# A recurrent attention layer with projections in split precision: what is split, what adds, and in which order

## The chip, the cores and the metric

The kernel runs on one core of a Trainium2 chip. The metric is the device time of one execution in microseconds (us), as the median of several runs. TensorE multiplies matrices into PSUM, VectorE and ScalarE work element by element and read PSUM, GpSimd can't read PSUM, SyncE issues transfers. Each engine works through its own instructions in their order; semaphores order the engines against each other.

## The reference, cut to what matters

x has 8 batches of 1024 tokens with 512 channels. The first half of the reference is attention with a recurrence along the tokens, over all of x; the second is a feed-forward layer in effect over the first 2048 tokens, which the change leaves alone.

```python
h = layernorm(x) * (1 + ca) + sa
xx = h shifted by one token
k = (h * mix_k + xx * (1 - mix_k)) @ Wk.T      # v and r alike, with mix_v, Wv and mix_r, Wr
sr = sigmoid(r)
for each token:                                # w = -exp(decay), u = time_first, per channel
    q = max(pp, u + k); e1 = exp(pp - q); e2 = exp(u + k - q)
    y = (e1 * aa + e2 * v) / (e1 * bb + e2)    # aa: numerator state, bb: denominator state
    q2 = max(pp + w, k); e1 = exp(pp + w - q2); e2 = exp(k - q2)
    aa, bb, pp = e1 * aa + e2 * v, e1 * bb + e2, q2
x = x + ga * ((sr * y) @ Wo.T)                 # ga: one gate per batch and channel
```

## The kernel before

**Tiles and steps.** The attention half goes through 16 steps s of 512 tokens (two per batch, h = 0 and 1). Within a step the 512 output channels are two pairs p of 128-channel tiles; a pair is counted as u = 2s + p, and its data are 128 partitions x 1024 (2 tiles x 512 tokens). Tokens lie along the free dimension, so that the recurrence is three scans of VectorE per tile: the running maximum (L734), the denominator state (L745) and the numerator state (L757).

**A step's work, before the recurrence.** x is loaded (L207), its statistics are taken (L662 to L676), ScalarE normalises it (L313), TensorE transposes it into the PSUM tile misc (L496), ScalarE modulates it into hT (L319). Each of the inputs of k, v and r is then a mix of hT and hT shifted by a token: a product on ScalarE (L332) and a sum on VectorE (L701). For k and v (SPLIT = 2, L46) the mix is split into a leading part, rounded by ScalarE (L349), and a rest, by a subtraction on VectorE (L711); the weights are split once at the start. The projection (L509) then takes three matmuls in a fast format per product: leading x leading, leading weight x rest, rest of the weight x leading. The projection of r takes one matmul in whole fp32 per product, which the profile records as two. Each of k, v and r has its own PSUM tile of two banks for one pair, `proj[m]`.

**The recurrence.** ScalarE copies k and v from PSUM into SBUF (L358) and takes r (L369: a clamp and an Exp). VectorE runs the maximum on k and makes kp, k less the maximum (L727). ScalarE makes from kp the weights of the state (L379: four clamps, two Exps) and of the output (L395). VectorE then runs the denominator scan (L740), multiplies the weights by v (L748, L760), runs the numerator scan (L753), adds the state to the output's numerator and denominator (L776, L766), multiplies the denominator by 1 + exp(-r) (L770), ScalarE inverts it by Ln and Exp (L408, L412), and VectorE multiplies (L781).

**The output.** Once per batch VectorE multiplies Wo by the batch's gate (L789). TensorE projects (L532) into misc, four rows of 128 tokens, two at a time; VectorE adds x, which SyncE loaded into xres (L797), and SyncE stores the step's 1 MB (L216).

**Order.** It is written out by hand for each engine in a function batch (L243, L447, L614, L878), the same body for every batch, with a loop over the middle batches. In an iteration s the engines work on pairs 2s and 2s+1, on the inputs of step s+1, on statistics of step s+2 and on the output of step s-1. The semaphores that the change touches: kp_ready (kp is made), mixlo_ready (a rest is made), e2v_ready and n2_ready (products with v), full_den_ready, res_ready (an output row is done), in_psum (a projection is done).

Of the kernel before, what the change touches and what calls it, by code (L numbers as in the profile page):

```python
# [19 lines left out]
P = 128  # L20
F32 = mybir.dt.float32
F32R = mybir.dt.float32r
# [13 lines left out]
ST = 512  # L36
# [9 lines left out]
SPLIT = 2  # L46
# [3 lines left out]
def attention(nc, io, per, scratch, out):  # L50
# [6 lines left out]
    with ExitStack() as ctx:  # L57
# [21 lines left out]
        k_bufs = sb("k_bufs", [P, 2, 2, ST])  # L79
        kb, kp = k_bufs[:, 0], k_bufs[:, 1]  # L80
        vb = sb("vb", [P, 2, 2, ST])
        r_bufs = sb("r_bufs", [P, 2, 2, ST])
        er = r_bufs[:, 0]
        wo_ga = sb("wo_ga", [P, CT, C])
        state_bufs = sb("state_bufs", [P, 2, 2, ST])
        e1, ha = state_bufs[:, 0], state_bufs[:, 1]
        gw = sb("out_weight", [P, 2, ST])
# [7 lines left out]
        w_raw = [t[:].rearrange("p a b c -> p (a b) c") for t in (k_bufs, vb, r_bufs)] + [wo_ga[:]]  # L95
        wmod1 = whole[:].rearrange("p m c t -> p (m c t)").rearrange("p (k n) -> p k n", k=CT)
# [3 lines left out]
        gate_rows, gate_abs = wo_ga[0:B, 0:2, :], wo_ga[0:B, 2:4, :]  # L100
# [48 lines left out]
        xres_loaded = sem("xres_loaded")  # L149
        gate_loaded = sem("gate_loaded")  # L150
        out_stored = sem("out_stored")
# [15 lines left out]
        k_ready = sem("k_ready")  # L167
        v_ready = sem("v_ready")
# [15 lines left out]
        den_ready = sem("den_ready")  # L184
# [3 lines left out]
        num_ready = sem("num_ready")  # L188
        y_ready = sem("y_ready")
        o_in_psum = sem("o_in_psum")  # L190
        wo_ready = sem("wo_ready")
# [3 lines left out]
        out_rows = out.rearrange("(s t p) c -> s p t c", t=TT_, p=P)  # L195
        block = ctx.enter_context(nc.Block())
# [9 lines left out]
        def _(sp):  # L206
# [9 lines left out]
            def residual(step, wait_stored):  # L216

                if wait_stored:
                    sp.wait_ge(out_stored, step * 16)
                sp.dma_start(xres[:], x_rows[bass.ds(step, 1)].rearrange("o p t c -> (o p) t c")  # L220
                             ).then_inc(xres_loaded, 16)
                sp.wait_ge(res_ready, step * 4 + 4)
                sp.dma_start(out_rows[bass.ds(step, 1)].rearrange("o p t c -> (o p) t c"), xres[:]
                             ).then_inc(out_stored, 16)
# [18 lines left out]
            def batch(b, first, left):  # L243

                for h in range(2):
# [19 lines left out]
                    if not (first and h == 0):  # L265
                        residual(s - 1, not first)
# [7 lines left out]
            step = STEPS - 1  # L274
            sp.wait_ge(out_stored, step * 16)
            sp.dma_start(xres[:], x_rows[step]).then_inc(xres_loaded, 16)
            for t in range(TT_):
                sp.wait_ge(res_ready, step * 4 + t + 1)
                sp.dma_start(out_rows[step, :, t], xres[:, t]).then_inc(out_stored, 16)
            sp.wait_ge(out_stored, (step + TT_) * 16)  # L280

        @block.gpsimd
        def _(pool):
# [8 lines left out]
                               pattern=[[-1, P]], channel_multiplier=1).then_inc(ident_ready, 1)  # L292

        @block.scalar
        def _(act):
# [36 lines left out]
            def mixprods(s, m, cs, old):  # L332

                if m == 0 and old:

                    act.wait_ge(mixlo_ready, s * 2 * SPLIT - 2)
                if m == 1 and old:

                    act.wait_ge(in_psum[2], s * 2)
                if m == 2:  # L340

                    act.wait_ge(mixlo_ready, s * 2 * SPLIT + 4)
# [6 lines left out]
            def mix_leading(s, m, old):  # L349

                if old:

                    act.wait_ge(in_psum[m], s * 2)
# [4 lines left out]
            def evacuate_kv(u, q, m, old):  # L358
                act.wait_ge(in_psum[m], u + 1)
                if old and m == 0:  # L360

                    act.wait_ge(kp_ready, u)
# [1029 lines left out]
```

## Time and profile before

| | |
|---|---|
| median of 3 runs | 1646.84 us (1646.61 to 1646.99) |
| profiled execution: its time, its span | 1645.78 us, 1644.0 us |
| busy in the span: TensorE, VectorE, ScalarE, GpSimd | 1580.9, 1076.0, 917.8, 8.3 us |
| instructions: TensorE, VectorE, ScalarE | 6085, 1409, 1251 |
| DMA | 93.62 MB, mean 57 GB/s |
| TensorE clock, mean granted | 0.989 of full speed |

A row's busy time adds up its records, and those of TensorE overlap, since it is a pipeline; so the distance from one start to the next tells its speed, and the recorded length doesn't. On VectorE and ScalarE, too, the end of one record lies a little over the start of the next. Idle time of an engine is told with what ended it. In the page's picture of the span in 40 slices, TensorE is 90% or more busy in all but a few slices, VectorE is so up to about 900 us and at 20 to 40% after that, where the feed-forward half runs.

### The profile page before, as it was taken

What the parts mean: (1) busy time and instruction counts of PE and PEld (TensorE: products, weight loads), DVE (VectorE), ACT (ScalarE), POOL (GpSimd) and SP (SyncE); (2) the same over time, 40 slices, a digit from 0 to 9 for tenths busy, and PEclk for the clock granted to TensorE, in tenths of its full rate; (3) what the DMA queues carried; (4) which work ended last, traced back from release to release, by engine and by line L of the source; (5) the groups of instructions that cost most, each with busy time, mean ns of one, the idle gap of its engine ahead of it and who ended that gap; (6) DMA issues with size and microseconds to landing.
All of it is one profiled execution on the core that took longest, in us unless ns stands there. A gap on an engine that the chain in (4) does not pass through costs nothing. (4 is left out here: it accounts for less than half of the span.)

```text
span 1644.0 us, 17248 instructions
## 1 busy us (share of the span) xinstructions
PE 1580.9 (96%) x6085; PEld 1113.7 (68%) x6085; DVE 1076.0 (65%) x1409; ACT 917.8 (56%) x1251; POOL 8.3 (1%) x14
## 2 busy tenths in 40 slices
PE   5989999999999999999999599999999999999997
PEld 3655666566665666565663488888888888888886
DVE  4899999999999999999894643232323332333336
ACT  4787887878878888888862562232323232222221
POOL 0000000000000000000000000000000000000000
PEclk9999999999999999999999799999999999999999
DMA  7001221112211122111311401010000000000212
GB/s 282 26 8 52 84 77 56 53 51 83 77 33 58 69 83 77 32 51 51 109 52 71 159 26 52 1 50 2 26 26 26 27 26 26 26 26 3 87 51 102
DMA packets 48277, 93.62 MB, mean 57 GB/s; under 512 B 3892, under 2 KB 3912, under 8 KB 48224
## 3 DMA queue, kind: packets, MB, share of 16 engines
q1 hardware_dynamic: 48224, 92.88, 16.3%
q8 instruction: 37, 0.61, 0.2%
q14 instruction: 16, 0.13, 0.0%
HBM read 71.87 MB, written 21.00 MB: 56 GB/s over the span
## 5 line engine op out<-in xcount | busy, mean ns | idle before, releaser
L1083 ACT ACTIVATE h_raw<-up 128x512 f32<-128x512 f32 x128 | 76.5, 597 | 470.0 <-PE up L1175 469.3
L1244 DVE TENSOR_TENSOR h_lo<-h_raw,h_hi 128x512 fp32r<-128x512 f32 x128 | 88.4, 692 | 242.3 <-ACT h_hi L1088 242.3
L528 PE MATMUL proj<-whole,wT 128*128 128x512 f32 x512 | 225.0, 593 | 2.0 <-DVE whole L707 2.0
L1254 DVE TENSOR_TENSOR y<-down,y 128x512 f32<-128x512 f32 x128 | 88.3, 691 | 211.7 <-PE down L1193 211.7
L546 PE MATMUL misc<-wo_ga,yT 128*128 128x512 f32 x512 | 225.1, 593 | 1.4 <-DVE wo_ga L794 1.4
L523 PE MATMUL proj<-mix_hi,wT_hi 128*128 128x512 f32 x512 | 215.5, 421 | 6.8 <-DVE mix_lo L714 6.8
L1173 PE MATMUL up<-xT_hi,w_hi 128*128 128x512 f32 x512 | 201.0, 393 | 5.1 <-issue 3.8
L524 PE MATMUL proj<-mix_lo,wT_hi 128*128 128x512 f32 x512 | 203.1, 397 | 0.0
L525 PE MATMUL proj<-mix_hi,wT_lo 128*128 128x512 f32 x512 | 203.1, 397 | 0.0
L1191 PE MATMUL down<-w_hi,h_hi 128*128 128x512 f32 x512 | 199.5, 390 | 0.9 <-ACT h_raw L1115 0.9
L1175 PE MATMUL up<-xT_hi,w_lo 128*128 128x512 f32 x512 | 200.1, 391 | 0.0
L1174 PE MATMUL up<-xT_lo,w_hi 128*128 128x512 f32 x512 | 199.9, 391 | 0.0
L1193 PE MATMUL down<-w_hi,h_lo 128*128 128x512 f32 x512 | 199.4, 389 | 0.0
L1192 PE MATMUL down<-w_lo,h_hi 128*128 128x512 f32 x512 | 199.4, 389 | 0.0
L546 PEld LDWEIGHTS misc<-wo_ga,yT 128*128 128x128 f32 x512 | 96.6, 190 | 119.0 <-issue 115.1
L528 PEld LDWEIGHTS proj<-whole,wT 128*128 128x128 f32 x512 | 97.2, 190 | 112.3 <-issue 107.0
L707 DVE SCALAR_TENSOR_TENSOR whole<-hT,one_less_mix,whole 128x512 f32<-128x512 f32 x192 | 134.9, 746 | 11.9 <-ACT whole L346 11.8
L346 ACT ACTIVATE whole<-hT,chan 128x512 f32<-128x512 f32 x192 | 123.9, 711 | 2.5 <-DVE mix_lo L714 2.5
L523 PEld LDWEIGHTS proj<-mix_hi,wT_hi 128*128 128x128 f32 x512 | 96.8, 189 | 39.9 <-DVE mix_lo L714 12.9
L1173 PEld LDWEIGHTS up<-xT_hi,w_hi 128*128 128x128 f32 x512 | 96.5, 189 | 27.3 <-issue 4.4
L524 PEld LDWEIGHTS proj<-mix_lo,wT_hi 128*128 128x128 f32 x512 | 96.9, 189 | 25.6 <-issue 4.8
L525 PEld LDWEIGHTS proj<-mix_hi,wT_lo 128*128 128x128 f32 x512 | 96.5, 189 | 23.5
(123 smaller groups left out, 2207.9 us busy)
## 6 DMA issues: line engine op xcount, KB each, us to landing
xin<-in_x SPq DMA_DIRECT2D x16, 1024.0 KB, 5.4
xres<-in_x SPq DMA_DIRECT2D x16, 1024.0 KB, 7.4
ffn_wraw<-in_w SPq DMA_DIRECT2D x16, 1024.0 KB, 5.4
out<-xres SPq DMA_DIRECT2D x15, 1024.0 KB, 4.7
x<-out SPq DMA_DIRECT2D x4, 1024.0 KB, 7.3
out<-y SPq DMA_DIRECT2D x16, 256.0 KB, 2.0
y<-out SPq DMA_DIRECT2D x3, 1024.0 KB, 12.0
whole<-in_wmod SPq DMA_DIRECT2D x1, 2048.0 KB, 14.5
```

Of the source, the lines that this page charges most:

```text
L523: nc.tensor.matmul(proj[m][:, i], hi, mix_hi[:, m, c], start=(c == 0), stop=False)
L524: nc.tensor.matmul(proj[m][:, i], hi, mix_lo[:, m, c], start=False, stop=False)
L525: last = nc.tensor.matmul(proj[m][:, i], lo, mix_hi[:, m, c], start=False, stop=(c == CT - 1))
L528: last = nc.tensor.matmul(proj[m][:, i], per["wT"][:, m - SPLIT, c, d * P:(d + 1) * P], mix[m][:, c], start=(c == 0), stop=(c == CT - 1))
L546: last = nc.tensor.matmul(misc[:, t % 2], yT[:, h, c, t * P:(t + 1) * P], wo_ga[:, c], start=(c == 0), stop=(c == CT - 1))
L707: nc.vector.scalar_tensor_tensor(out=mix[m][:, c], in0=hT[:, c, 0:ST], scalar=per["one_less_mix"][:, m, c:c + 1], in1=mix[m][:, c], op0=AL ...
L1173: nc.tensor.matmul(up[:, f], hi, xT_hi[:, c, ts], start=(c == 0), stop=False)
L1174: nc.tensor.matmul(up[:, f], hi, xT_lo[:, c, ts], start=False, stop=False)
L1175: last = nc.tensor.matmul(up[:, f], lo, xT_hi[:, c, ts], start=False, stop=(c == CT - 1))
L1191: nc.tensor.matmul(down[:, t], hi, w2_hi[:, q, f], start=(f == 0), stop=False)
L1192: nc.tensor.matmul(down[:, t], hi, w2_lo[:, q, f], start=False, stop=False)
L1193: last = nc.tensor.matmul(down[:, t], lo, w2_hi[:, q, f], start=False, stop=(f == FT - 1))
```

## The change

- SPLIT is 3: r is projected like k and v, so its mix and its weight are split too. The rest of a mix (mix_lo) now lies on the bytes of the whole mix, in place; a mix is made again only when both pairs' projections have read it.
- k and v are no longer copied: VectorE reads them in PSUM, and TensorE waits for kp_ready (k) and for n2_ready and e2v_ready (v) before it writes the next pair.
- The two sums of the output's numerator and denominator with the states go to accumulating DMAs that GpSimd issues, SBUF onto SBUF, 512 KB each; num and the weight gw have a buffer for each of the two pairs.
- Wo is no longer multiplied by the gate: VectorE multiplies each projected row by it. x isn't loaded for the residual: SyncE copies the step's x to the output, DRAM to DRAM, and GpSimd adds the rows to it by accumulating DMAs, two rows (512 KB) at a time, one at a time in the last step.
- The order of TensorE, ScalarE and VectorE is written anew. TensorE transposes step s+2 in iteration s, and projects k of the second pair ahead of r of the first.

```diff
-SPLIT = 2
+SPLIT = 3
-        mix_lo = sb("mix_lo", [P, SPLIT, CT, ST], F32R)
-        whole = sb("whole", [P, 2, CT, ST])
-        mix = [whole[:, 0], whole[:, 1], whole[:, 1]]
+        whole_at = nc.sbuf_base
+        whole = sb("whole", [P, SPLIT, CT, ST])
+        mix_lo = nc.alloc_sbuf_tensor_at("mix_lo", [P, SPLIT, CT, ST], F32R, offset=whole_at)
+        mix = [whole[:, 0], whole[:, 1], whole[:, 2]]
...
# SyncE
-            def residual(step, wait_stored):
...
+            def residual(step, half, second):
+                if second:
+                    sp.wait_ge(out_stored[1], step * 16)
+                sp.dma_start(out_tokens[bass.ds(step, 1)], x_tokens[bass.ds(step, 1)]).then_inc(x_copied[half], 16)
...
-                    if not first and h == 0:
-                        sp.wait_ge(wo_ready, b * 4)
+                    if not first and h == 1:
+                        sp.wait_ge(res_ready, b * 8)
                         load_gate(b)
...
# GpSimd
+            def add_states(u, p, q, old):
+                st = state[:, p]
+                if old:
+                    pool.wait_ge(den_added, u * 16)
+                pool.wait_ge(n2_ready, u + 1)
+                pool.wait_ge(den_state, u * 2 + 2)
+                pool.dma_start(gw[:, q], st[:, 2, :, 0:ST], accum_op=ALU.add).then_inc(den_added, 16)
+                if old:
+                    pool.wait_ge(num_added, u * 16)
+                pool.wait_ge(num_state, u * 2 + 2)
+                pool.dma_start(num[:, q], st[:, 1, :, 0:ST], accum_op=ALU.add).then_inc(num_added, 16)
+            def add_to_out(step):
+                pool.wait_ge(x_copied[step % 2], step // 2 * 16 + 16)
+                for t in range(0, TT_, 2):
+                    pool.wait_ge(res_ready, step * 4 + t + 2)
+                    pool.dma_start(out_rows[step, :, t:t + 2], xres[:, t:t + 2], accum_op=ALU.add
+                                   ).then_inc(out_stored[t // 2], 16)
+            for s in range(STEPS):
+                for p in range(2):
+                    add_states(s * 2 + p, p, p, s * 2 + p > 0)
+                if s > 0:
+                    add_to_out(s - 1)
...
# ScalarE, an iteration (ahead: there is a step s+1)
-                        modulate(s + 1, nb, range(0, 2), False)
+                        modulate(s + 1, nb, range(CT), False)
+                        mixprods(s + 1, 0, range(CT), True)
                     evacuate_r(u, behind)
-                        mixprods(s + 1, 0, range(0, 2), True)
-                    log_den(u)
-                    evacuate_kv(u + 1, 1, 0, True)
-                        modulate(s + 1, nb, range(2, 4), False)
-                    inverse(u)
-                        mixprods(s + 1, 0, range(2, 4), True)
+                        mix_leading(s + 1, 0)
+                    log_den(u, 0)
+                    inverse(u, 0)
                     state_weights(u + 1, 1)
-                        mix_leading(s + 1, 0, True)
-                    evacuate_kv(u + 1, 1, 1, behind)
+                    output_weight(u + 1, 1, 1, behind)
                         mixprods(s + 1, 1, range(CT), True)
-                    output_weight(u + 1, 1, True)
-                        mix_leading(s + 1, 1, True)
                         rstd_of(s + 2)
+                        normalise(s + 2, h)
                     evacuate_r(u + 1, True)
-                        evacuate_kv(u + 2, 0, 0, True)
+                        mix_leading(s + 1, 1)
+                    log_den(u + 1, 1)
+                    inverse(u + 1, 1)
                         mixprods(s + 1, 2, range(CT), True)
-                    log_den(u + 1)
-                        normalise(s + 2, h)
-                    inverse(u + 1)
                         state_weights(u + 2, 0)
-                        evacuate_kv(u + 2, 0, 1, True)
-                        output_weight(u + 2, 0, True)
+                        mix_leading(s + 1, 2)
+                        output_weight(u + 2, 0, 0, True)
...
# TensorE
                     if old:
-                        pe.wait_ge((k_ready, v_ready, r_taken)[m], u)
+                        pe.wait_ge((kp_ready, n2_ready, r_taken)[m], u)
+                        if m == MV:
+                            pe.wait_ge(e2v_ready, u)
...
-                    project(s, h, 1, u + 1, range(0, 1), True)
                     project(s, h, 1, u + 1, range(1, 3), True)
                         out_project(s - 1, b - 1 + h, 1 - h, range(0, 2), ahead)
                         project(s + 1, 1 - h, 0, u + 2, range(0, 1), True)
                         out_project(s - 1, b - 1 + h, 1 - h, range(2, 4), ahead)
-                        project(s + 1, 1 - h, 0, u + 2, range(1, 3), True)
+                        project(s + 1, 1 - h, 0, u + 2, range(1, 2), True)
+                        transposes(s + 2, h, range(0, 2), behind)
+                        project(s + 1, 1 - h, 1, u + 3, range(0, 1), True)
+                        transposes(s + 2, h, range(2, 4), True)
+                        project(s + 1, 1 - h, 0, u + 2, range(2, 3), True)
...
# VectorE: weighted_output, denominator, numerator and gate_projection are gone
             def weighted_values(u, q):
-                dve.wait_ge(v_ready, u + 1)
+                dve.wait_ge(in_psum[1], u + 1)
                 dve.wait_ge(den_state, u * 2 + 2)
-                nc.vector.tensor_tensor(ha[:], ha[:], vb[:, q], ALU.mult).then_inc(e2v_ready, 1)
+                nc.vector.tensor_tensor(ha[:], ha[:], proj[1][:], ALU.mult).then_inc(e2v_ready, 1)
+                dve.wait_ge(gw_ready, u + 1)
+                nc.vector.tensor_tensor(num[:, q], gw[:, q], proj[1][:], ALU.mult).then_inc(n2_ready, 1)
...
+            def full_denominator(u, q):
                 dve.wait_ge(er_ready, u + 1)
+                dve.wait_ge(den_added, u * 16 + 16)
...
-                    nc.vector.tensor_tensor(xres[:, t], misc[:, t % 2], xres[:, t], ALU.add).then_inc(res_ready, 1)
+                    nc.vector.tensor_tensor(xres[:, t], misc[:, t % 2], gate[:], ALU.mult).then_inc(res_ready, 1)
```

VectorE's new order in an iteration, as the new body has it:

```python
shift(s + 1, 1 - h, False)
denominator_states(u, 0); weighted_values(u, 0); numerator_states(u, 0)
add_shifted(s + 1, 0, range(CT)); stats(s + 2, h, b * 16 + 32, range(0, 2), True)
full_denominator(u, 0); state_start(u + 1, 1, h); running_max(u + 1, 1)
mix_rest(s + 1, 0, (0, 2)); output(u, 0, 0, h, s, not first)
stats(s + 2, h, b * 16 + 32, range(2, TT_), True)
denominator_states(u + 1, 1); aggregate(); weighted_values(u + 1, 1)
neg_mean_rstd(s + 2, True); numerator_states(u + 1, 1)
residual(s - 1, b - 1 + h, range(0, 2), not first); add_shifted(s + 1, 1, range(CT))
full_denominator(u + 1, 1); state_start(u + 2, 0, 1 - h); running_max(u + 2, 0)
mix_rest(s + 1, 1, (0, 2)); residual(s - 1, b - 1 + h, range(2, 4), not first)
add_shifted(s + 1, 2, range(CT)); output(u + 1, 1, 1, h, s, not first); mix_rest(s + 1, 2, (0, 2))
```

## Rows read from the trace of the kernel before

**Rows 1.** Timeline, SyncE: start us, length us, engine, line, transfer, count

```profile
168.67 0.38 SPq L223 DMA_DIRECT2D out<-xres  x1
...
793.78 0.39 SPq L223 DMA_DIRECT2D out<-xres  x1
...
905.66 2.03 SPq L1037 DMA_DIRECT2D y<-out  x4
```

**Rows 2.** Busy us by engine (and records) in one turn of two steps

```profile
core 0: us, PE busy (x) PEld busy (x) DVE busy (x) ACT busy (x) POOL busy (x), PEclk, DMA share, GB/s
377.04:481.22 104.18, 103.50 (x353) 63.54 (x352) 99.58 (x127) 86.21 (x113) 0.00 (x0) 1.00 0.18 63
```

**Rows 3.** Timeline, TensorE: whole r projection, transposes, two split matmuls 21 apart

```profile
58.27 7.03 PE L528 MATMUL proj<-whole,wT 128*128 128x512 f32 x16
65.14 1.04 PE L505 MATMUL misc<-ident,xin 128*128 128x128 f32 x8
...
66.48 0.40 PE L525 MATMUL proj<-mix_hi,wT_lo 128*128 128x512 f32 x1
...
71.38 0.39 PE L525 MATMUL proj<-mix_hi,wT_lo 128*128 128x512 f32 x1
```

**Rows 4.** Timeline, VectorE, in a turn

```profile
376.99 1.87 DVE L669 BATCH_NORM_STATS2 bn<-xin 128x6 f32<-128x512 f32 x3
...
391.52 2.46 DVE L734 TENSOR_TENSOR_SCAN state<-w,state,k_bufs 128x512 f32<-128x512 f32 x2 [0.98 <-ACT k_bufs L366]
394.02 1.22 DVE L738 TENSOR_TENSOR k_bufs<-k_bufs,state 128x1024 f32<-128x1024 f32 x1
395.16 1.41 DVE L707 SCALAR_TENSOR_TENSOR whole<-hT,one_less_mix,whole 128x512 f32<-128x512 f32 x2
...
399.82 2.46 DVE L745 TENSOR_TENSOR_SCAN state<-state_bufs,state 128x512 f32<-128x512 f32 x2 [0.79 <-ACT state_bufs L393]
402.19 0.36 DVE L674 BATCH_NORM_AGGREGATE mv<-bn 128x2 f32<-128x6 f32 x4
402.46 1.19 DVE L714 TENSOR_TENSOR mix_lo<-whole,mix_hi 128x1024 fp32r<-128x1024 f32 x1
403.57 1.22 DVE L751 TENSOR_TENSOR state_bufs<-state_bufs,vb 128x1024 f32<-128x1024 f32 x1
...
408.21 2.72 DVE L707 SCALAR_TENSOR_TENSOR whole<-hT,one_less_mix,whole 128x512 f32<-128x512 f32 x4
410.84 1.29 DVE L802 TENSOR_TENSOR xres<-misc,xres 128x512 f32<-128x512 f32 x2
412.04 2.36 DVE L714 TENSOR_TENSOR mix_lo<-whole,mix_hi 128x1024 fp32r<-128x1024 f32 x2
...
446.52 2.49 DVE L794 TENSOR_TENSOR wo_ga<-wT,gate 128x512 f32<-128x512 f32 x4
```

**Rows 5.** Groups by line: busy us, mean ns, idle before; misc lies in PSUM

```profile
L802 DVE TENSOR_TENSOR xres<-misc,xres 128x512 f32<-128x512 f32 x64 | 41.3, 685 | 11.8 <-PE misc L546 11.8
...
L794 DVE TENSOR_TENSOR wo_ga<-wT,gate 128x512 f32<-128x512 f32 x32 | 19.9, 685 | 0.0
```

**Rows 6.** Timeline, ScalarE, in a turn

```profile
395.28 0.72 ACT L385 ACTIVATE state_bufs<-k_bufs,neg_w 128x512 f32<-128x512 f32 x1 [0.29 <-DVE k_bufs L738]
...
398.69 1.04 ACT L393 ACTIVATE state_bufs<-state_bufs 128x1024 f32<-128x1024 f32 x1
...
412.35 1.10 ACT L375 ACTIVATE r_bufs<-proj,r_floor 128x1024 f32<-128x1024 f32 x1
413.48 1.15 ACT L377 ACTIVATE r_bufs<-r_bufs,r_floor 128x1024 f32<-128x1024 f32 x1
```

**Rows 7.** Transfers by line: count, KB each, median us to landing

```profile
xin<-in_x SPq DMA_DIRECT2D x16, 1024.0 KB, 5.4
xres<-in_x SPq DMA_DIRECT2D x16, 1024.0 KB, 7.4
...
out<-xres SPq DMA_DIRECT2D x15, 1024.0 KB, 4.7
...
y<-out SPq DMA_DIRECT2D x3, 1024.0 KB, 12.0
...
out<-xres SPq DMA_DIRECT2D x4, 256.0 KB, 2.0
```

More of the change, by code:

```diff
@@ L265, in batch @@
                     if not (first and h == 0):
-                        residual(s - 1, not first)
+                        residual(s - 1, 1 - h, not first)
             batch(0, True, 2)
@@ L272, in _ @@
             batch(B - 1, False, 0)
[L274 to L280, printed above, removed]
+            residual(STEPS - 1, 1, True)
         @block.gpsimd
@@ L292, in _ @@
                                pattern=[[-1, P]], channel_multiplier=1).then_inc(ident_ready, 1)
+            def add_states(u, p, q, old):
[20 more added lines that the diff above has]
+                    add_to_out(s - 1)
+            step = STEPS - 1
+            pool.wait_ge(x_copied[1], B * 16)
+            for t in range(TT_):
+                pool.wait_ge(res_ready, step * 4 + t + 1)
+                pool.dma_start(out_rows[step, :, t], xres[:, t], accum_op=ALU.add).then_inc(out_stored[t // 2], 16)
+            for half in range(2):
+                pool.wait_ge(out_stored[half], (step + 2) * 16)
         @block.scalar
@@ L332, in mixprods @@
             def mixprods(s, m, cs, old):
[L334 to L342, printed above, removed]
+                if old:
+                    act.wait_ge(in_psum[m], s * 2)
                 for c in cs:
@@ L545, in out_project @@
                     for c in range(CT):
-                        last = nc.tensor.matmul(misc[:, t % 2], yT[:, h, c, t * P:(t + 1) * P], wo_ga[:, c],
+                        last = nc.tensor.matmul(misc[:, t % 2], yT[:, h, c, t * P:(t + 1) * P],
+                                                per["wT"][:, MO - SPLIT, c],
                                                 start=(c == 0), stop=(c == CT - 1))
@@ L609, in _ @@
             project(0, 0, 0, 0, range(1, 2), False)
-            pe.wait_ge(wt_even, 4)
-            pe.wait_ge(wt_odd, 4)
+            pe.wait_ge(wt_even, 2)
+            pe.wait_ge(wt_odd, 2)
+            pe.wait_ge(hT_ready, 4)
+            transposes(1, 1, range(0, 2), False)
+            project(0, 0, 1, 1, range(0, 1), True)
+            transposes(1, 1, range(2, 4), False)
             project(0, 0, 0, 0, range(2, 3), False)
@@ L618, in batch @@
                     ahead = not (last and h == 1)
-                    if ahead:
-                        if first:
-                            pe.wait_ge(hT_ready, s * 4 + 4)
-                        if first and h == 1:
-                            pe.wait_ge(gates_taken, 3)
-                        transposes(s + 1, 1 - h, range(0, 2), not first)
-                    project(s, h, 1, u + 1, range(0, 1), True)
-                    if ahead:
-                        transposes(s + 1, 1 - h, range(2, 4), not first)
+                    behind = not (first and h == 0)
                     project(s, h, 1, u + 1, range(1, 3), True)
-                    behind = not (first and h == 0)
                     if behind:
@@ L862, in _ @@
             aggregate()
+            mix_rest(0, 2, (0, 2))
             neg_mean_rstd(1, True)
@@ L948, in _ @@
             modulation_rows(mod2_ps, SCALE2, mod2_ready)
-            residual(STEPS - 1, range(TT_))
+            residual(STEPS - 1, B - 1, range(TT_), True)
 def ffn(nc, io, per, out):
```

187 lines of the change are left out of this document (66 added, 121 removed).

## The prediction

> **What bounds the kernel now.** I read the page's slices first: TensorE 90% or more busy nearly throughout, VectorE too until the attention half ends. Then the SyncE rows [rows 1]: the residual of step 0 is stored at 168.67 and that of step 12 at 793.78, so a step of 512 tokens takes 625.1 / 12 = 52.09 us; the second half of the kernel, which nothing here touches, starts at 905.66. Then one loop turn of two steps by engine [rows 2]: 104.18 us, of which TensorE 103.50, VectorE 99.58, ScalarE 86.21, GpSimd nothing, clock 1.00 (2.4 GHz). TensorE is the bound with 51.75 of 52.09 us a step; VectorE follows with 49.8. A gain must come from TensorE's work, and VectorE must leave room for it.
>
> **TensorE's sum.** Sixteen records of a whole fp32 product take from 58.27 to 65.14, 6.87 us [rows 3]. Split matmuls start 4.90 us apart over 21 of them (66.48 to 71.38), 0.233 us each; 24 make one projection of one channel pair in 5.60 us. The r projection goes from whole to split: 6.87 - 5.60 = 1.27 us less, twice a step: 51.75 becomes 49.2 us, and 32 times over the kernel 40.6 us. All other TensorE work stays: the output projection only takes its moving operand from the untouched weight. No new kind of matmul appears, so this term has no unknown. The 0.34 us a step that TensorE is idle now I leave as it is.
>
> **VectorE's sum.** Distances of starts [rows 4]: a 1024-wide two-operand instruction 1.14 (394.02 to 395.16), the two scans of a pair 2.37 (399.82 to 402.19), or 2.50 where the next needs their result, a subtraction for the rest of a split 1.11, four mix sums 2.63, two residual rows 1.20, three statistics 1.87. Removed per step: two denominator and two numerator sums, 4 x 1.14 = 4.6, and the weight-times-gate products, 2.49 every second step, 1.2. Added: two subtractions for r's rest, 2.2. Net -3.5, so 46.3 us a step. ScalarE loses four copies of about 1 us and gains two: 41 us. Neither becomes the bound by its sum. The residual row now multiplies PSUM by the gate instead of adding the loaded x: the same form, no change.
>
> VectorE now reads k and v in PSUM (ten instructions a step). By rows that costs nothing: a product with one operand in PSUM and one with both in SBUF take 685 ns alike [rows 5]. For a scan no row has a PSUM operand. Below, a scan (1.26 us for 512 elements, twice a product) hides the reading: 0. Above, I allow it 0.1 us, six times a step in the chain that follows at most, 0.6 us. I take 0.
>
> By the Trainium skill (VectorE: DVE Perf Modes, "The TRN2 errata") an instruction with a PSUM source has 120 cycles of fixed cost against 58, 65 ns more at 0.96 GHz; by that rule eight instructions of the chain would add 0.5 us. The two 685 ns rows contradict it for this form, and I go by them.
>
> **The new order: does the chain fit under 49.2?** The engines are in-order, so I walk one step, u and u+1 its two pairs. TensorE now runs R(u), V(u+1), R(u+1), two rows of output projection, K(u+2), two more rows, V(u+2), transposes, K(u+3), transposes, R(u+2). The copies of k and v out of PSUM are gone, so K of the next pair waits for VectorE's kp, and V for the two products that read v. The first of these is done early (kp of u+1 some 10 us before K(u+2)). The tight loop is another:
> - R(u) ends; ScalarE takes it with two instructions (412.35 to 414.63 [rows 6]), 2.3.
> - VectorE, from the full denominator of u to the rest of v's split: full denominator 1.14, state start and running max with kp 3.76, two rests 2.22, output 1.14, two statistics 1.2, denominator scans 2.37, aggregation 0.3, the two v products 2.3, small 0.1, numerator scans 2.37, residual 1.20, mix sums 2.63, full denominator 1.14, state start and running max 3.76, two rests 2.22: 27.9 us.
> - Then V(u+2), K(u+3), R(u+2) with two transpose groups of 0.87 (65.14 to 66.48 less two matmuls): 18.5.
> Sum 48.7, against 49.2 of TensorE's own: 0.5 us to spare. The wait of the denominator scans for ScalarE's four ReLUs and two Exps (395.28 to 399.73, 4.5 us) is covered by the rests, output and statistics, 4.56.
>
> **What the DMA sums must meet.** The denominator sum, 512 KB added in SBUF, starts when both products with v are through and is waited for by the full denominator, ahead of everything in that chain. Cover in pair u+1: numerator scans 2.37, residual 1.20, mix sums 2.63, small 0.1: 6.3, with the spare 6.8 us. In pair u there is more: from the rest of v's split to the products 12.1 us pass on VectorE, while R's arrival takes 20.8: 8.7, with the spare 9.2. The numerator sum has 10 us or more. What stands behind a late one on VectorE is the running max of the next pair and v's rest, and TensorE's V waits for that; a stall passes through in full.
>
> Nothing in this trace adds by DMA, and GpSimd issues none. Bounds by the nearest rows [rows 7]: below 2.0 us, the plain store of 256 KB, which can't be undercut by twice the bytes; above 12.0 us, megabyte loads in a queue. An add of 512 KB reads 1 MB (both operands), as much as the megabyte store out of SBUF in 4.7, and then writes, as much again as a small transfer, 2.0. I take 6.7, near the store's row: it just fits; but GpSimd's way of issuing has no row, and x, the DRAM copy and the two sums share the engines. So I add a stall of 0.3 us in 14 steps, 4.0. At the ends: 2.0 costs 0; 12.0 costs (12.0 - 6.8) + (12.0 - 9.2) = 8.0 us a step, 112 us.
>
> By the Trainium skill (DMA: Bandwidth & Descriptors, "Anatomy of one DMA") a GpSimd-issued transfer takes 2.0 us + bytes / 436 GB/s; with both operands counted (its "SDMA does more than copy") I estimate 4.4 us. By that rule no step stalls, and the time is that of the first rival. No run here shows it yet.
>
> **The rest.** SyncE loses the residual's load and its store and gains a DRAM to DRAM copy of the step's 1 MB, issued right behind the load of x. The sum into the output waits for that copy: it goes out at the start of a step, and the first residual comes 25 us later; the slowest row, 12.0, is hidden, and if it were not, GpSimd's queue would hold the next state sum. The gate's load (one in two steps) has a step. GpSimd's queue per step: four state sums, two output sums; the output sums are issued when their rows are ready, 20 us before the next state sum. The start: r's weight is now split, four more subtractions of 0.69 against two copies, 0 to 2.8 us, I take 1.5. The end: the last 256 KB row is added instead of stored (2.0 us [rows 7]); it reads before it writes, so 2.0 more (0 to 2.7, the megabyte store less this row).
>
> **Sum.** The profiled execution took 1645.78 (span 1644.0). 1645.78 - 40.6 + 1.5 + 2.0 + 4.0 = 1612.7. It lies 1.06 below the median 1646.84, so the forecast is 1614 us. Its own range, with 5 to 8 us for the sum: stalls of 0 to 1.2 a step, 1610 to 1627.
>
> **Rivals.**
> 1. The DMA sum is quick (4.4 to 5 us), no stall: 1645.78 - 40.6 + 3.5 + 1.06 = 1610. For it: a 256 KB store lands in 2.0. Against: software issue. 0.15.
> 2. The DMA sum takes over 9.3 us: slower. Stall per step (L - 6.8) + (L - 9.2); it decides where 14 stalls eat the 37.1 us left, 2.65 a step, L = 9.3. At L = 10: 4.0 a step, 56 us, 1666; at 12: 1722. For it: loads of a megabyte behind others take 7.4 and 12.0 in this trace, and three DMA streams now run beside the sum. Against: the busy share of the DMA engines is 0.18, and 512 KB is half of those transfers. 0.24.
> 3. The sum takes 8 to 9.3 us: 1627 to 1647. 0.06.
> 4. ScalarE's order becomes the bound: normalise (2.9 us) now stands ahead of the taking of R(u+1), which has 1.2 us to spare before the full denominator. If statistics arrive so late that all of it is exposed, 1.7 us a step, 24 us: 1634. For it: a strict order. Against: the statistics are aggregated 9 us ahead. 0.07.
> The forecast itself: 0.48. That r split saves nothing can't be: k and v run in that form already.
>
> **Chances.** A measurement of this kernel tells about 0.2% (3.3 us) from no change. Faster: 0.48 + 0.15 + 0.07, less 0.01, and most of rival 3: 0.73. Within 0.2%: 0.03. Slower: 0.24. The range reaches from 1606 (the quick sum and none of the ends' cost) to 1658 (L = 9.7: 2.9 + 0.5 a step, 48 us over 1610); what lies above it is the greater part of rival 2, about 0.18.
>
> **What would show it.** Right: 48 split matmuls of r per step at 0.233 us, a step of 49.2 to 50.0 us by the same rows, TensorE busy over 98% of a turn, VectorE near 92.6 of it, no k or v copies, and no long wait of the full denominator for the DMA. Wrong: steps over 52 us with VectorE idle ahead of the full denominator, ended by a DMA (rival 2), or by ScalarE's r (rival 4); or products and scans on PSUM longer than 1.14 and 1.19 us.

## The result, and the profile after

The changed kernel took 1660.78 us (median of 4 runs, 1658.54 to 1662.49); the kernel before took 1646.91 on the same chip. The ratio is 1.0086, with a 95% interval of 1.0071 to 1.0101: slower by 0.9%, where 1614 us and a range of 1606 to 1658 had been forecast. The profiled execution took 1662.49 us, its span is 1660.7. The feed-forward half starts 17.4 us later than before and is as long as it was (737.7 us against 738.3), so the loss lies in the attention half.

SyncE's timeline of the changed kernel (start, length, engine, line, transfer), which answers to [rows 1], with the load of x (L206) and the new DRAM copy of x (L217) of each step:

```profile
388.45 0.38 SPq L206 DMA_DIRECT2D xin<-in_x  x1
389.19 1.01 SPq L217 DMA_DIRECT2D out<-in_x  x1
...
438.28 0.38 SPq L206 DMA_DIRECT2D xin<-in_x  x1
438.99 0.55 SPq L217 DMA_DIRECT2D out<-in_x  x1
...
493.61 0.38 SPq L206 DMA_DIRECT2D xin<-in_x  x1
...
923.02 1.77 SPq L998 DMA_DIRECT2D y<-out  x4
```

From load to load the steps are unequal. Busy time by engine of these two, and of ten steps together (compare [rows 2]; the columns are the same):

```profile
388.45:438.28 49.83, 49.33 (x194) 34.65 (x193) 45.40 (x59) 41.79 (x55) 6.74 (x6) 1.00 0.53 109
438.28:493.61 55.33, 51.14 (x194) 35.72 (x193) 47.63 (x59) 41.83 (x55) 7.89 (x7) 0.97 0.46 96
...
179.28:704.31 525.03, 500.26 (x1921) 350.39 (x1920) 465.13 (x585) 418.02 (x541) 73.11 (x60) 0.99 0.50 103
```

The first step is what was forecast: 49.83 us, TensorE busy 49.33 of it (49.2 predicted). The second is 5.5 us longer, TensorE stands idle for 4.2 us of it, and the granted clock falls to 0.97. Ten steps take 525.03 us where the kernel before took 520.68 for the same ten:

```profile
179.15:699.83 520.68, 517.30 (x1761) 317.63 (x1760) 497.68 (x626) 431.12 (x560) 0.00 (x0) 1.00 0.18 63
```

So TensorE had 17 us less to do in them and was waiting for 21 us more.

VectorE's timeline shows for what: the full denominator (L760) in each of the two steps, with the idle time before it and what ended it:

```profile
396.31 1.22 DVE L760 SCALAR_TENSOR_TENSOR out_weight<-kp_er,out_weight 128x1024 f32<-128x1024 f32 x1 [2.43 <-ACT kp_er L377]
...
450.00 1.23 DVE L760 SCALAR_TENSOR_TENSOR out_weight<-kp_er,out_weight 128x1024 f32<-128x1024 f32 x1 [6.28 <-DMA out_weight<-state]
```

Over the kernel it waits 54.0 us in 10 waits for the denominator's sum. GpSimd's timeline has the issues of these two sums, and of the numerator's sum behind the second one:

```profile
386.18 1.23 POOL L288 DMA_DIRECT2D out_weight<-state  x1 [8.18 <-DVE num L748]
...
437.63 1.22 POOL L288 DMA_DIRECT2D out_weight<-state  x1 [8.28 <-DVE num L748]
450.29 1.22 POOL L293 DMA_DIRECT2D num<-state  x1 [11.44 <-issue]
```

and the trace gives the time from issue to landing of each of the two:

```profile
DMA to landing us min/median/max: 5.6/5.6/5.6
...
DMA to landing us min/median/max: 12.3/12.3/12.3
```

The same transfer takes 5.6 us in one step and 12.3 in the next. What differs is the lead: the first is issued 2.27 us ahead of SyncE's load of x (386.18 to 388.45), the second 0.65 us (437.63 to 438.28). Among the trace's packets the first sum's begin 1.8 us after its issue; the second's begin 4.5 us after it, at 442.1, and the load's at 439.3.

The medians of the transfers, which answer to [rows 7], hide this:

```profile
xin<-in_x SPq DMA_DIRECT2D x16, 1024.0 KB, 8.2
out_weight<-state POOLq DMA_DIRECT2D x32, 512.0 KB, 5.1
num<-state POOLq DMA_DIRECT2D x32, 512.0 KB, 5.0
...
out<-xres POOLq DMA_DIRECT2D x4, 256.0 KB, 4.5
...
out<-in_x SPq DMA_DIRECT2D x16, 10.1
```

Half of the 32 denominator sums belong to the second pair of a step and meet nothing; they set the median.

A late sum costs more than its lateness. TensorE's timeline in an earlier disturbed step, where V waits for the rest of its split:

```profile
373.48 0.79 PE L514 MATMUL proj<-mix_hi,wT_hi 128*128 128x512 f32 x1 [3.30 <-DVE mix_lo L709]
374.07 0.63 PE L515 MATMUL proj<-mix_lo,wT_hi 128*128 128x512 f32 x1
...
376.21 0.63 PE L514 MATMUL proj<-mix_hi,wT_hi 128*128 128x512 f32 x1
...
377.24 0.39 PE L514 MATMUL proj<-mix_hi,wT_hi 128*128 128x512 f32 x1
377.47 0.40 PE L515 MATMUL proj<-mix_lo,wT_hi 128*128 128x512 f32 x1
```

After 3.30 us of idle time the matmuls start 0.43 us apart for some 3 us, and then 0.233 again. The granted clock of the first of these stretches is 0.50, the lower of its two levels (1.2 GHz):

```profile
373.48:376.21 2.73, 2.73 (x7) 2.15 (x8) 2.73 (x5) 2.73 (x4) 0.00 (x0) 0.50 0.94 168
```

The kernel with the waits removed (below) needs 493.19 us of TensorE in ten steps, this one 500.26: 7 us of the loss are TensorE's same work at a lower granted clock.

### The profile page after: what moved, and what is told of

The parts are those of the page before. It is cut to its first block and busy times, and to the rows that moved or that the text cites. A ratio compares the mean times of both kernels' runs of the same rounds, so it can differ in the third digit from the quotient of the medians.

```text
span 1660.7 us, 17619 instructions
## 1 busy us (share of the span) xinstructions
PE 1558.1 (94%) x6341; PEld 1169.5 (70%) x6341; DVE 1022.8 (62%) x1347; ACT 897.6 (54%) x1221; POOL 126.3 (8%) x112
## 5 line engine op out<-in xcount | busy, mean ns | idle before, releaser
L514 PE MATMUL proj<-mix_hi,wT_hi 128*128 128x512 f32 x768 | 320.1, 417 | 35.1 <-DVE mix_lo L709 35.1
L515 PE MATMUL proj<-mix_lo,wT_hi 128*128 128x512 f32 x768 | 308.9, 402 | 0.0
L516 PE MATMUL proj<-mix_hi,wT_lo 128*128 128x512 f32 x768 | 308.4, 402 | 0.0
L536 PE MATMUL misc<-wT,yT 128*128 128x512 f32 x512 | 227.3, 597 | 8.0 <-DVE xres L779 8.0
L514 PEld LDWEIGHTS proj<-mix_hi,wT_hi 128*128 128x128 f32 x768 | 147.9, 193 | 84.8 <-DVE mix_lo L709 47.2
L536 PEld LDWEIGHTS misc<-wT,yT 128*128 128x128 f32 x512 | 97.0, 191 | 122.6 <-issue 114.7
L515 PEld LDWEIGHTS proj<-mix_lo,wT_hi 128*128 128x128 f32 x768 | 148.0, 193 | 36.8 <-issue 3.3
L516 PEld LDWEIGHTS proj<-mix_hi,wT_lo 128*128 128x128 f32 x768 | 147.7, 192 | 36.6
L709 DVE TENSOR_TENSOR mix_lo<-whole,mix_hi 128x1024 fp32r<-128x1024 f32 x96 | 112.9, 1217 | 1.8 <-ACT mix_hi L367 1.8
L1152 PEld LDWEIGHTS down<-w_hi,h_hi 128*128 128x128 f32 x512 | 96.1, 188 | 21.2 <-issue 1.3
```

The lines of the kernel that those rows point to most:

```text
L514: nc.tensor.matmul(proj[m][:, i], hi, mix_hi[:, m, c], start=(c == 0), stop=False)
L515: nc.tensor.matmul(proj[m][:, i], hi, mix_lo[:, m, c], start=False, stop=False)
L516: last = nc.tensor.matmul(proj[m][:, i], lo, mix_hi[:, m, c], start=False, stop=(c == CT - 1))
L536: last = nc.tensor.matmul(misc[:, t % 2], yT[:, h, c, t * P:(t + 1) * P], per["wT"][:, MO - SPLIT, c], start=(c == 0), stop=(c == CT - 1))
L1152: nc.tensor.matmul(down[:, t], hi, w2_hi[:, q, f], start=(f == 0), stop=False)
```

## The experiments

All are edits of the changed kernel; ratios are to the kernel before, with 95% intervals. Theory A: the denominator's sum meets the load and the DRAM copy of x. Theory B: adding by DMA on GpSimd's queue is late by itself. Theory C: the new order of work is the loss.

**Both transfers late.** SyncE waits for the sum before it issues the load and the copy:

```
+                    sp.wait_ge(den_added, s * 32 + 16)
                     if left > h:
                         sp.wait_ge(xnT_in_psum, s * 4 + 8)
                         load_x(b + 1 + h, 1 - h)
```

> SyncE issues the 1 MB load of x and the DRAM copy of x only after the denominator's sum of the step's first pair has landed. Theory A (that sum meets these two, issued in the same microsecond, in every other step): all steps as long as the undisturbed one, about 49.8 us, no DMA wait left ahead of the full denominator, the sum's landing near 5 us throughout, total about 1620 us (1612 to 1630). Theory B (the accumulating DMA on GpSimd's queue is late by itself): steps go on alternating 49.8 and 55.3, 1655 to 1665 us. Theory C (the new order costs it, through the chain first matmul group, ScalarE, full denominator): the DMA wait shrinks but the pair of steps stays near 105 us, 1645 to 1665 us.

It took 1626.82 us, ratio 0.9882 (0.9866 to 0.9899). Two of its steps, and who ended the waits of the full denominator (us in all, times, longest):

```profile
380.06:430.06 50.00, 49.37 (x194) 34.67 (x193) 46.45 (x60) 41.78 (x54) 7.32 (x6) 1.00 0.51 110
430.06:479.86 49.80, 49.32 (x194) 34.62 (x193) 46.41 (x59) 41.71 (x54) 7.31 (x6) 1.00 0.50 105
```

```profile
DVE out_weight L761 <- ACT kp_er L378: 41.1, 17, 5.0
...
DVE out_weight L761 <- DMA out_weight<-state: 2.2, 1, 2.2
```

The alternation is gone, the one DMA wait left is in the last step, and the sums of the first pairs land after 5.0 to 5.1 us, but for two early ones (5.2 and 5.5). Theories B and C fall: the same sum and the same order run at 49.9 us a step.

**Only the copy late, and only the load late.**

```
 def residual(...):
+    if late: sp.wait_ge(den_added, step * 32 + 48)       # the copy late
     sp.dma_start(out_tokens..., x_tokens...)
---
     residual(s - 1, ...)          # the copy at the load's old moment
+    sp.wait_ge(den_added, s * 32 + 16)                   # the load late
+    load_x(b + 1 + h, 1 - h)
```

> Only the DRAM copy of x waits for the denominator's sum of the step's first pair; the 1 MB load of x is issued as in the changed kernel. Theory A with the load as the partner: the alternation stays, landings near 12 us in the bad steps, 1650 to 1662 us. Theory A with the copy as the partner: as with both late, about 1620 us. Both share it: some 1635 to 1645 us. Theory B and C: no change, 1655 to 1665 us.

> The DRAM copy of x is issued at the moment at which the load of x was issued, and the load only after the denominator's sum of the step's first pair has landed. Theory A with the load as the partner: about 1620 us and steps of 49.8 us. Theory A with the copy as the partner: the alternation stays, 1650 to 1665 us. Theory B and C: no change, 1655 to 1665 us.

They took 1655.80 (1.0064, 1.0047 to 1.0082) and 1651.78 us (1.0040, 1.0025 to 1.0056). Neither transfer is the partner alone: with either at that moment the steps alternate. A disturbed and an undisturbed step of the one with the copy late:

```profile
384.71:440.31 55.60, 52.19 (x194) 36.67 (x193) 47.41 (x60) 41.97 (x55) 7.82 (x7) 0.94 0.52 105
440.31:490.13 49.82, 49.33 (x194) 34.67 (x193) 45.44 (x58) 41.73 (x55) 6.80 (x6) 1.00 0.48 99
```

The sum landed after 9.5 us there, not 12.3, and yet the step is as long. VectorE's timeline of that step shows a second wait, ahead of the product that needs the numerator's sum (L771):

```profile
393.53 1.23 DVE L762 SCALAR_TENSOR_TENSOR out_weight<-kp_er,out_weight 128x1024 f32<-128x1024 f32 x1 [3.40 <-DMA out_weight<-state]
...
403.06 1.23 DVE L771 TENSOR_TENSOR yT<-num,out_weight 128x1024 f32<-128x1024 f32 x1 [2.25 <-issue]
```

GpSimd issued the numerator's sum at 393.82, 0.3 us after the denominator's had landed, the late copy was issued at 393.71, and that sum took 9.2 us in its turn. Putting a transfer off moved the meeting to the next sum.

**The denominator's sum on VectorE, and both sums on VectorE.**

```
+    nc.vector.tensor_tensor(gw[:, q], gw[:, q], state[:, q, 2, :, 0:ST], ALU.add).then_inc(den_added, 1)
-    pool.dma_start(gw[:, q], st[:, 2, :, 0:ST], accum_op=ALU.add).then_inc(den_added, 16)
...                                     # the waits; with both sums, num likewise behind its scans
```

> Only the denominator's sum goes back to VectorE, as one addition of two bf16 tiles (about 1.14 us) after the n2 product of each pair; the numerator's sum and the residual's addition stay DMAs. Theories A and B (the late denominator's DMA is the loss): steps of about 50 us, all alike, VectorE at about 48 us of them, 1615 to 1630 us. Theory C (the new order itself): 1645 us or more.

> Both recurrence sums go back to VectorE, two additions of 1.13 us in each pair; only the residual's addition stays a DMA. VectorE would be busy 46.4 + 4 x 1.13 = 50.9 us of a step, more than TensorE's 49.3. If VectorE then sets the steps: 51 to 52.5 us each, 1645 to 1665 us. If it stays hidden behind TensorE but for the excess: about 1640 us. With the denominator's sum alone on VectorE it was 1637.7 us.

(The tiles are fp32; the first text calls them bf16 wrongly. The addition's 1.13 us is right.) They took 1637.73 (0.9946, 0.9930 to 0.9963) and 1668.49 us (1.0131, 1.0116 to 1.0147). A step with one sum on VectorE, and two with both:

```profile
378.28:428.94 50.66, 49.31 (x194) 34.62 (x193) 48.60 (x62) 41.76 (x55) 4.88 (x4) 1.00 0.40 88
```

```profile
338.77:390.73 51.96, 49.34 (x194) 34.67 (x193) 49.70 (x62) 41.82 (x55) 2.44 (x2) 1.00 0.24 61
390.73:444.22 53.49, 50.87 (x194) 35.81 (x193) 52.67 (x65) 41.88 (x55) 2.44 (x2) 0.97 0.27 64
```

One sum is hidden but for 0.8 us a step and gets 1637.7, above the 1615 to 1630 expected. With both, the two steps take 52.7 us on average, VectorE is busy for 51.2 of it and TensorE for 50.1, and the 1668.5 lie 3.5 over the range for the case that VectorE sets the steps. So the split pays with one sum left on VectorE, but not with both.

**The split of r undone,** with the transfers late, and with them at their old moments:

```
-SPLIT = 3
+SPLIT = 2
-            mix_leading(s + 1, 2)
-            mix_rest(s + 1, 2, (0, 2))
...                                     # the same at the start, and the waits for the weights
```

> The kernel with both transfers late, without the split of r: r's products go through TensorE in fp32 again, 16 matmuls a pair instead of 24, and its leading and rest parts are not computed on ScalarE and VectorE. If TensorE sets the steps, as predicted: 2.54 us more a step, 49.97 + 2.54 = 52.5 us, in all 40.6 us more, 1662 to 1668 us. If the steps are set by VectorE or by waits on DMAs: under 1650 us, since VectorE has 2.4 us less to do in a step.

> The changed kernel with its transfers at their old moments, without the split of r. A step of TensorE is 51.6 us then, and VectorE has 2.3 us of slack more. If a late denominator's sum costs what exceeds that slack (12.4 us of landing, 8.5 us of cover, 3.9 us late, 1.6 us of it left in a bad step): 1650 to 1658 us. If the split's faster TensorE alone exposes the sum: no loss beside the kernel without split and with late transfers, 1643 to 1647 us. If a landing of 12 us costs its full 3.9 us and the slow clock behind it whatever TensorE does: above 1665 us.

They took 1645.09 (0.9995, 0.9985 to 1.0004) and 1646.02 us (0.9998, 0.9989 to 1.0007). The first missed its 1662 to 1668. Its steps are 51.6 us with TensorE busy all the time, 1.7 more than with the split, where I had added 2.54 to a step that has 0.6 us of waits; and its start is quicker: TensorE comes to the second half of the transposes for step 3 at 170.67 instead of 174.01, though the steps up to there are longer. The second run is the telling one. Without the split the transfers at their old moments cost nothing at all, not the 5 to 12 us that I had worked out. Ten of its steps, and the sum of one step with the load and copy behind it (GpSimd's row, then SyncE's):

```profile
171.62:687.30 515.68, 515.68 (x1761) 318.18 (x1760) 442.53 (x565) 397.38 (x521) 73.10 (x60) 1.00 0.51 104
```

```profile
426.50 1.22 POOL L288 DMA_DIRECT2D out_weight<-state  x1 [6.54 <-DVE num L748]
```

```profile
429.53 0.38 SPq L206 DMA_DIRECT2D xin<-in_x  x1
430.24 0.54 SPq L217 DMA_DIRECT2D out<-in_x  x1
```

The sum leads by 3.03 us and lands after 5.3. So a slower TensorE does not absorb a late sum. The sum is never late: the transposes that release the load now come 3 us after VectorE's product that releases the sum.

**More space for GpSimd's descriptors,** alone, with both transfers late, and with both late and an early last copy:

```
-dynamic_dma_scratch_size=1024
+dynamic_dma_scratch_size=1280
---                                     # the early last copy
-            residual(STEPS - 1, 1, True)
+            residual(STEPS - 1, 1, True, STEPS - 2)
```

> The changed kernel as it was, its transfers issued at their old moments, with only GpSimd's space for DMA descriptors a quarter larger (1280 for 1024). Theory A (the denominator's sum meets the load and the DRAM copy on the DMA engines): more space changes nothing in the meeting, steps still alternate, landings of 12 us or more in the bad ones, 1655 to 1670 us. Rival (the queue's space is the cause: the sum's descriptors come late): landings near 5 us throughout, 1620 to 1630 us.

> Both transfers late and the larger space for descriptors (1280), the last copy at its old moment. If the space is worth what the run with the early last copy and 1280 showed over the one with 1024 (1621.6 against 1631.2): 1617 to 1622 us. If the space only mends what the early last copy had cost (1631.2 against 1626.8): about 1622 to 1627 us.

> The kernel with both transfers late, and the DRAM copy of the last step's x no longer waits for the residual's sum of the step before (it waits for the one before that). With both late alone, the last step's additions to the output waited 10.0 us for this copy, and the output was complete 7.35 us after the last residual, against 2.4 us before the change. Theory A with the copy as the tail's cost: the last additions follow the residuals at once, about 4.7 us after the last one, 1624 us (1623 to 1626). Rival: the last two copies, now issued together, hold back the numerator's sums of the last two pairs, and the output product waits: 1627 to 1630 us.

> The kernel of the run with the early last copy, with GpSimd's space for DMA descriptors a quarter larger (1280 instead of 1024). Until now a second 512 KB sum starts no sooner than 5.3 us after the first. If that is the space for descriptors: the numerator's sum starts within 2 us of the denominator's where its data is ready, both share the engines and the denominator's lands later, by up to 4 us; where its cover holds, no change in time (1622 to 1626 us), where it doesn't, 1626 to 1640 us. If the spacing is the transfer itself: spacing 5.3 us as before and the same time.

Alone it took 1646.97 us (1.0012, 0.9997 to 1.0027; single runs from 1640.5 to 1655.7), between theory A's figure and its rival's. Two of its steps:

```profile
380.70:430.62 49.92, 49.29 (x194) 34.63 (x193) 46.35 (x60) 41.77 (x55) 7.20 (x7) 1.00 0.53 110
430.62:485.54 54.92, 51.17 (x194) 35.76 (x193) 47.52 (x59) 41.83 (x55) 7.85 (x7) 0.97 0.46 97
```

In both the sum is late, with landings of 8.7 and 12.0 us. In the first that costs nothing: VectorE waits 2.6 us for it where ScalarE alone makes it wait 2.4, and the numerator's sum no longer stands behind it. The second is as long as before. That step's issues in the run with the early last copy and the larger space (GpSimd's timeline):

```profile
422.88 1.21 POOL L289 DMA_DIRECT2D out_weight<-state  x1 [9.99 <-DVE num L749]
425.31 1.22 POOL L294 DMA_DIRECT2D num<-state  x1 [1.23 <-DVE state L755]
```

The two are 2.4 us apart, and what ended the wait are VectorE's scans. With 1024 the two sums of a pair are issued 5.3 us apart at the least, and the profile names nothing that ended the wait. So the spacing was the space for descriptors. With both transfers late it makes 1626.82 into 1621.27 us (0.9848, 0.9834 to 0.9861). The early last copy alone missed: 1631.24 us (0.9908, 0.9893 to 0.9923). Two copies were issued together at 831.05, the numerator's sum of the last step's first pair landed after 11.9 us, and VectorE waited 5.4 us for it; its rival had that, at 1627 to 1630. With the larger space it is 1621.62 us (0.9853, 0.9839 to 0.9866), the same as without the early copy and just under the 1622 to 1626 expected where the cover holds.

**Only the lead.** Here the transfers wait for VectorE's scans, not for the sum's landing; they are issued while the sum is still in flight:

```
+                    sp.wait_ge(num_state, s * 4 + 2)
                     if left > h:
...
-            with sp.Fori(1, B - 2) as b:
+            for b in range(1, B - 2):
```

> The changed kernel, its load of x and DRAM copy held back only until the numerator's scans of the step's first pair are done, some 2.5 us behind the issue of the denominator's sum (by their rows: a product, then two scans of 2.46 us together); SyncE's loop over the batches is written out, so that these waits are constants. The transfers are still in flight together with the sum. In the traces so far every sum with a transfer issued 0.58 to 0.79 us behind it landed after 8.7 to 12.4 us, and every one with a lead of 2.05 us or more after 5.0 to 5.9 us. If the order of issue decides: landings of 5.1 to 5.9 us in every step, no DMA wait ahead of the full denominator, 1624 to 1632 us. If the sharing of the engines decides, whoever is first: landings of 7 to 10 us, 1640 to 1655 us.

It took 1621.37 us, ratio 0.9848 (0.9832 to 0.9865), with the old space for descriptors, a little under the 1624 to 1632 expected if the order decides. Ten steps, one sum on GpSimd, SyncE's transfers behind it, and the landing of that sum:

```profile
175.82:673.92 498.10, 493.19 (x1922) 346.51 (x1921) 464.41 (x585) 417.42 (x541) 73.10 (x60) 1.00 0.52 108
```

```profile
423.15 1.22 POOL L289 DMA_DIRECT2D out_weight<-state  x1 [8.13 <-DVE num L749]
```

```profile
424.89 0.37 SPq L206 DMA_DIRECT2D xin<-in_x  x1
425.30 1.38 SPq L217 DMA_DIRECT2D out<-in_x  x1
```

```profile
DMA to landing us min/median/max: 5.9/5.9/5.9
```

A lead of 1.74 us is enough: it decides how far ahead of SyncE's transfers the sum is issued, not that they are in flight together. (SyncE's loop is written out here too, and no run has that alone; with the loop kept, both transfers late had already ended the alternation.) The same over all kernels that add the denominator by DMA, the sum of a step's first pair in steps 2 to 12 of each trace (11 traces, 121 sums), by how long after the sum's issue SyncE issued its next transfers:

| SyncE's transfers behind the sum's issue | sums | landing, us (least, median, most) |
|---|---|---|
| two, load at 0.61 to 0.66, copy at 1.05 to 1.37 us | 7 | 11.8, 12.3, 12.3 |
| one at 0.58 to 0.79 us, a second after 1.40 us or later | 21 | 8.7, 9.6, 10.2 |
| first at 1.73 us | 11 | 5.8, 5.9, 5.9 |
| first at 2.0 to 2.4 us | 12 | 5.3, 5.6, 5.7 |
| first at 2.9 to 3.5 us | 15 | 5.1, 5.3, 5.9 |
| first at 5.0 us or more (after the landing) | 55 | 5.0, 5.1, 5.6 |

For a copy behind the load the border lies between 1.37 and 1.40 us; a first transfer between 0.79 and 1.73 us is in no run. The packets in these traces show more than the landings do. A lone sum's first packet comes 1.8 us after its issue, its last 2.75 us later (median). Where the load comes within 0.8 us, the load's first packet is 1.7 to 2.0 us after the sum's issue and the sum's first one 3.4 to 4.8; then both move, some 64 KB in half a microsecond each, where the lone sum moves some 92. With the copy alone at that moment the sum starts after 1.8 us as ever, but its packets take 6.9 to 7.6 us. From a lead of 1.73 us on the sum again starts after 1.8 us, and SyncE's first packet comes only 4.6 us or more after the sum's issue, when most of the sum has moved. So a sum that is met too early starts late or shares the engines, or both; why a start slips by so much isn't shown. GpSimd's record of the issue is 1.22 us long. The Trainium skill (Perfetto Trace Analysis, "DMA Instruction — SWDGE (GPSIMD)") says that such a record ends when the last descriptor is written, not when data has moved; the table agrees, in that a sum loses much only to what is issued during that record or just after it.

## Why the prediction was wrong, point by point

**The step that failed is the stall in "What the DMA sums must meet".** It ended in: "x, the DRAM copy and the two sums share the engines. So I add a stall of 0.3 us in 14 steps, 4.0." The term was far too small: ten steps lose 27 us by it (525.03 less 498.10), and the whole kernel 39.4 (1660.78 less the last experiment's 1621.37), because I made of the landing one number for all steps. The lone sum takes 5.0 to 5.1 us, inside both covers and below the 6.7 taken; the estimate of 4.4 from the Trainium skill (DMA: Bandwidth & Descriptors, "Anatomy of one DMA") was 0.6 too low, closer than mine. What I did not work out is when SyncE issues the load relative to the sum, though both moments follow from the same walk through the step: the load is released by the last transposes, the sum by VectorE's second product with v. The split itself moves them together, from a lead of 3.0 us to one of 0.65 or 2.27.

**The cover was right.** In the disturbed step ScalarE is done with r at 446.02 (444.87 and 1.15), 8.4 us after the sum's issue at 437.63, where 8.7 had been predicted for pair u. The sum came 4.0 us after that. In steps 2 to 12 the lead is 0.61 to 0.74 us seven times, with landings of 9.5 to 12.3, and 2.25 to 3.28 four times, each of these after a disturbed step or at the start. What sets the lead anew after a stall was not tried.

**Rival 2 had the sign and half of the mechanism.** It asked for a landing over 9.3 us and named "three DMA streams", but its price assumed that landing in every pair. Only first pairs meet the transfers, seven of eleven, and five of these meet both.

**What it left out:** a numerator's sum behind a late denominator's (the descriptor space), and TensorE's lower clock after each wait, 7 us in ten steps. The prediction let a stall pass "through in full", and it came to more than that.

**TensorE's sum was right in kind, a little large.** Ten steps need 517.30 us before and 493.19 without stalls, 2.4 a step for the 2.54 predicted. An r takes 6.87 us in every one of these steps before, as in [rows 3]; what the missing 0.13 is was not traced.

**VectorE and PSUM were right.** 46.4 us a step for 46.3 predicted. The scan and the subtraction that now read k in PSUM:

```profile
L729 DVE TENSOR_TENSOR_SCAN state<-w,state,proj 128x512 f32<-128x512 f32 x64 | 78.4, 1268 | 2.1
...
L733 DVE TENSOR_TENSOR kp_er<-proj,state 128x1024 f32<-128x1024 f32 x32 | 39.2, 1224 | 1.1
```

Before, out of SBUF, they took 1272 and 1225 ns. The 65 ns of the Trainium skill (VectorE: DVE Perf Modes, "The TRN2 errata"), weighed in the prediction, are not seen here either.

**The ends were too cheap.** With the stalls gone the kernel still takes 1621.4 us, not 1614; profiled 1622.44 for the 1612.7 of the sum, 9.7 more. The steps aren't the reason. The sum kept TensorE's idle time, so it stands for steps of 52.07 - 2.54 + 0.3 = 49.8 us, and ten of them take 49.81 each. From TensorE's first output projection of step 1 to that of step 13 the kernel before needs 625.1 us (191.2 to 816.3) and the last experiment 597.7 (191.2 to 788.9), 27.4 less, where 27.1 had been forecast.

The start gains nothing: both kernels come to the first of these moments at 191.2, though six projections of r had got shorter by then, 7.6 us, of which the forecast gave back 1.5. Up to there, before and in the last experiment:

```profile
0.00:191.20 191.20, 164.02 (x589) 101.21 (x590) 154.99 (x212) 139.31 (x190) 0.84 (x10) 0.97 0.27 97
0.00:191.20 191.20, 160.12 (x637) 113.11 (x638) 150.92 (x207) 138.11 (x189) 15.62 (x22) 0.93 0.45 123
```

TensorE is busy for 3.9 us less, not 7.6, at a granted clock of 0.93 instead of 0.97, and waits 3.9 us more. The end is 3.8 us longer (from 816.3 to 905.66 before, from 788.9 to 882.10 now) where 0.5 less had been forecast. Of these 4.3 us too much, 2.0 lie behind the last residual: the feed-forward half starts 2.4 us after it before and 6.4 in the last experiment (5.9 after the change), where 2.0 more had been taken. Ahead of it, in the last step, VectorE waits 5.0 us for ScalarE's r and 2.2 for the denominator's sum, which it did not before; how much of this reaches the end was not separated.

**Rivals 1, 3 and 4.** Rival 1 had the lone landing nearly right, 4.4 to 5 for 5.0 to 5.1 us, but with the sums of all first pairs near that (both transfers late) the kernel took 1626.8 us, not 1610. The 8 to 9.3 us of rival 3 are no sum's: in steps 2 to 12 of the changed kernel the first sums land after 5.2 to 5.6 or 9.5 to 12.3 us. For rival 4 no run shows ScalarE's order as the bound; it ends a wait of the full denominator of some 2.4 us a step (41.1 us in 17) with both transfers late, where TensorE is busy for 49.3 of 49.9 us.

## What to carry to other kernels

For a transfer that is waited for within microseconds, work out what the other queues issue within a microsecond or two of it; the median landing says nothing of that, and one wait that puts the other transfers second can turn a loss into a gain (1660.8 to 1626.8 us here from one line, 1621.4 with the wait ended sooner). Making one engine faster moves the moments at which it releases transfers, so a part that is free alone may collide with another: without the split the transfers cost the sums nothing, with it and no new wait the kernel lost. When a wait is removed, look for the next transfer in line; here the meeting moved from the denominator's to the numerator's sum.

## What the runs showed of the hardware that was not expected

- A 512 KB addition in SBUF by GpSimd's DMA lands after 5.0 us alone, and after 9.6 or 12.3 us (medians) when one or two megabyte transfers of SyncE are issued within 1.4 us behind it. The Trainium skill (DMA: Bandwidth & Descriptors, "Queues, rings and completion order") has each DMA engine take turns between queues packet by packet. The packets agree once both transfers have begun, some 64 KB in half a microsecond each. By that alone a sum should lose a share in each of these cases; but met by the load it begins up to 3.0 us late, and with a lead of 1.73 us or more it is SyncE's transfer that begins late, and the sum loses 0.9 us or less.
- The two sums of a pair are issued no less than 5.3 us apart with 1024 for GpSimd's descriptors, and 2.3 us apart at the least with 1280.
- A 256 KB row that is added to the output by GpSimd's DMA takes 4.5 us, 2.0 as SyncE's plain store [rows 7].
